# Expert weights as rows from DRAM in a one-core vision tower, and slice weights prepared on GpSimd

## The diff under test

Part one, the experts. The gate's weights, turned by TensorE, are copied as 16 rows (`gateT`), stored to DRAM, and read back eight times, each time two rows broadcast over 64 partitions each, into SBUF tiles that are free by then (`t1`, `etx`). `dispatch`, its selector `sel` and the high and low parts are gone. The weightings start in pair 4 rather than pair 2, with up to five in one pair, and read these tiles. Products of pairs 5 to 7 are no longer copied by ScalarE: VectorE reads them in PSUM. The gate's matmuls stand behind `up(0)` rather than `up(1)`, and the first gating steps ahead of `hidden(0)`. Part two, layer 0: the slice weights are scaled and split on GpSimd, 1/temp is made earlier, and three clock-keeping products stand before the first attention's mixing.

```diff
+        gateT = sb("gateT", [E, T])
+        gate_rows = nc.dram_tensor("gate_rows", [E, T], F32, kind="Internal").ap()
...
+        GATED = 1
+        GROUP_OF = (0, 0, 1, 1, 1, 2, 2, 2)
+        WEIGHTED = {4: ((), (0, 1)), 5: ((2, 3, 4), (5, 6)), 6: ((7, 8), (9,)), 7: ((10, 11), ())}
+        def wide(j):
+            return t1[:, j, :] if j < HH else etx[:, :, :, :, :].rearrange("p s h a n -> p (s h a n)")[:, (j - HH) * T:(j - HH + 1) * T]
...
+            sp.wait_ge(s["d_sb"], 2)
+            sp.dma_start(gate_rows, gateT[:, :]).then_inc(s["d_sb"], 16)
+            sp.wait_ge(s["d_sb"], 2 + 16)
+            for j in range(PAIRS):
+                sp.dma_start(wide(j), gate_rows[2 * j:2 * j + 2, :].unsqueeze(1).to_broadcast([2, D, T])).then_inc(s[f"wide{GROUP_OF[j]}"], 16)
...
             def keep_product(j, i):
                 act.wait_ge(s["e_down"], 2 * j + i + 1)
-                if j >= PRODUCTS:
-                    act.wait_ge(s["e_w"], 2 * (j - PRODUCTS) + i + 1)
-                evac(product[:, 2 * (j % PRODUCTS) + i, :], bank[6 + i][:, 0:HALF]).then_inc(s["e_y"], 1)
+                evac(product[:, 2 * j + i, :], bank[6 + i][:, 0:HALF]).then_inc(s["e_y"], 1)
...
-                if j == GATED + 1:
-                    act.wait_ge(s["d_ps"], 1)
-                    act.wait_ge(s["d_zero"], 3)
-                    evac(dispT[0:D, 0:NT // 2 * R], bank[5][0:D, 0:NT // 2 * R]).then_inc(s["d_sb"], 1)
...
-                    if j >= 2 and u < 2:
+                    if 2 <= j < PRODUCTS + 2 and u < 2:
                         keep_product(j - 2, u)
-            for j in (PAIRS - 2, PAIRS - 1):
-                for i in range(2):
-                    keep_product(j, i)
+                    if j == GATED + 1 and u == 0:
+                        act.wait_ge(s["d_ps"], 1)
+                        nc.scalar.activation(gateT[:, 0:NT // 2 * R], bank[5][0:E, 0:NT // 2 * R], ACT.Copy, scale=0.5).then_inc(s["d_sb"], 1)
...
+            nc.gpsimd.tensor_tensor(ws[:, :, :], ws[:, :, :], rtemp[:, :].unsqueeze(2).to_broadcast([128, H, S]), ALU.mult).then_inc(s["ws_sb"], 1)
+            pool.wait_ge(s["ws_sb"], 2)
+            nc.gpsimd.tensor_copy(wsh[:, :, :], ws[:, :, :]).then_inc(s["ws_sb"], 1)
+            pool.wait_ge(s["ws_sb"], 3)
+            nc.gpsimd.tensor_tensor(wsl[:, :, :], ws[:, :, :], wsh[:, :, :].bitcast(F32), ALU.subtract).then_inc(s["ws_sb"], 1)
...
-            nc.vector.tensor_tensor(ws[:, :, :], ws[:, :, :], rtemp[:, :].unsqueeze(2).to_broadcast([128, H, S]), ALU.mult).then_inc(s["ws_sb"], 1)
             mask_attention()
-            cp(wsh[:, :, :], ws[:, :, :]).then_inc(s["ws_sb"], 1)
-            nc.vector.tensor_tensor(wsl[:, :, :], ws[:, :, :], wsh[:, :, :].bitcast(F32), ALU.subtract).then_inc(s["ws_sb"], 1)
...
             split_first()
             dve.wait_ge(s["ln_ps"], 6)
+            rest_turned(6)
             split_rest()
-            rest_turned(6)
...
-            hidden(0)
-            hidden(1)
             dve.wait_ge(s["g_ps"], 1)
...
             step(nc.vector.tensor_reduce(gr[:, :], gc[:, :, :], AX_X, ALU.max))
-            hidden(2)
+            hidden(0)
+            hidden(1)
...
-            hidden(6)
-            step(nc.vector.tensor_tensor(gw[:, :, :], gc[:, :, :], gs1[:, :, :], ALU.add))
-            dve.wait_ge(s["d_zero"], 2)
-            step(nc.vector.tensor_copy(gsplit[:, :, 0:E], gw[:, :, :]))
-            nc.vector.tensor_tensor(gsplit[:, :, LOW:LOW + E], gw[:, :, :], gsplit[:, :, 0:E].bitcast(F32), ALU.subtract).then_inc(s["g_disp"], 1)
+            hidden(5)
+            nc.vector.tensor_tensor(gw[:, :, :], gc[:, :, :], gs1[:, :, :], ALU.add).then_inc(s["g_disp"], 1)
...
             def weighted(d):
-                dve.wait_ge(s["e_y"], d + 1)
-                dve.wait_ge(s["db_ps"], d + 1)
+                j, i = divmod(d, 2)
+                dve.wait_ge(s[f"wide{GROUP_OF[j]}"], 16 * wide_loads(GROUP_OF[j]))
+                if j < PRODUCTS:
+                    dve.wait_ge(s["e_y"], d + 1)
+                    values = product[:, d, :]
+                else:
+                    dve.wait_ge(s["e_down"], d + 1)
+                    values = bank[6 + i][:, 0:HALF]
                 if d >= SHARES:
                     dve.wait_ge(s["e_acc"], d - SHARES + 1)
-                nc.vector.tensor_tensor(share[:, d % SHARES, :], product[:, d % (2 * PRODUCTS), :], bank[spread_bank(d)][:, 0:HALF], ALU.mult).then_inc(s["e_w"], 1)
+                nc.vector.tensor_tensor(share[:, d % SHARES, :], values, wide(j)[:, i * HALF:(i + 1) * HALF], ALU.mult).then_inc(s["e_w"], 1)
...
             pe.wait_ge(s["ao_bias"], 1)
+            keep_clock(2, 3)
...
                     if j >= 1:
-                        pe.wait_ge(s["e_y"], 2 * (j - 1) + i + 1)
+                        pe.wait_ge(s["e_y"] if j - 1 < PRODUCTS else s["e_w"], 2 * (j - 1) + i + 1)
...
-            def dispatch(d):
...
-                mm_(bank[spread_bank(d)][:, 0:HALF], sel[:, 2 * j:2 * j + 2, :].rearrange("p e d -> p (e d)"),
-                    dispT[:, i * HALF:(i + 1) * HALF]).then_inc(s["db_ps"], 1)
```

More of the change, by code:

```diff
@@ L44, in vit_tower_kernel @@
     assert D == SL and S == 64 and B * HP == P and HW <= SL and B == 2 * GH * (NT - 1) + 2 and HID == P and C == 3
-    LOW = 32
     NORM_FILL = (4, 8, 6, 6)
@@ L138, in vit_tower_kernel @@
         rev = sb("rev", [P, E])
-        pick = sb("pick", [128, E])
-        sel = sb("sel", [128, E, D], F32R)
         twin = sb("twin", [128, D])
@@ L228, in vit_tower_kernel @@
         gth = sb("gth", [P, NT])
-        gsplit = sb("gsplit", [P, NT, D], F32R)
-        dispT = sb("dispT", [128, T], F32R)
+        gateT = sb("gateT", [E, T])
+        gate_rows = nc.dram_tensor("gate_rows", [E, T], F32, kind="Internal").ap()
         total = sb("total", [128, TP])
@@ L253, in vit_tower_kernel @@
             warm tokwT_ps tokwT_sb re_even re_odd pix_ps pix_even pix_odd tok_ps h_upd
-            wT_ps wT_sb ab_ps ab_sb pick gram_ps gram_even gram_odd ws_ps ws_sb rt wvo_ps wvo_sb vo_ps vo_hi vo_sb l1_ps l1_sb
+            wT_ps wT_sb ab_ps ab_sb gram_ps gram_even gram_odd ws_ps ws_sb rt wvo_ps wvo_sb vo_ps vo_hi vo_sb l1_ps l1_sb
             ln_st ln_mv ln_cen ln_std ln_rstd ln_xn ln_ps ln_xT
@@ L260, in vit_tower_kernel @@
             t_ps t_sb
-            w_hi w_lo x_hi x_hi_last x_lo g_ps g_sub g_exp g_step g_disp d_zero sel d_ps d_sb e1_ps e2_ps db_ps e_silu e_hid e_down e_y e_w e_acc e_fin h_turned h_sum
+            w_hi w_lo x_hi x_hi_last x_lo g_ps g_sub g_exp g_step g_disp wide0 wide1 wide2 twin d_ps d_sb e1_ps e2_ps e_silu e_hid e_down e_y e_w e_acc e_fin h_turned h_sum
             e_turn e_act e_dve stored""".split()
@@ L322, in col, with weighted_at, wide_loads @@
             return v.rearrange("(n a) -> n a", a=1)
[L325 to L334, removed]
+        GATED = 1
+        GROUP_OF = (0, 0, 1, 1, 1, 2, 2, 2)
+        WEIGHTED = {4: ((), (0, 1)), 5: ((2, 3, 4), (5, 6)), 6: ((7, 8), (9,)), 7: ((10, 11), ())}
+        assert len(GROUP_OF) == PAIRS
+        def weighted_at(j, place):
+            return WEIGHTED[j][place] if j in WEIGHTED else ()
+        def wide(j):
+            return t1[:, j, :] if j < HH else etx[:, :, :, :, :].rearrange("p s h a n -> p (s h a n)")[:, (j - HH) * T:(j - HH + 1) * T]
+        def wide_loads(group):
+            return GROUP_OF.count(group)
         xv = x.rearrange("b c (hp i) w -> c b hp (i w)", hp=HP)
@@ L771, in masked_values @@
                                             imgmask[:, :].unsqueeze(2).to_broadcast([P, GH, D]), ALU.mult)
-            pool.wait_ge(s["pick"], 2)
-            nc.gpsimd.tensor_copy(sel[:, :, :], pick[:, :].unsqueeze(2).to_broadcast([128, E, D])).then_inc(s["sel"], 1)
-            nc.gpsimd.tensor_tensor(twin[:, :], ident[:, 0:D], ident[:, D:2 * D], ALU.add).then_inc(s["sel"], 1)
+            nc.gpsimd.tensor_tensor(twin[:, :], ident[:, 0:D], ident[:, D:2 * D], ALU.add).then_inc(s["twin"], 1)
             pool.wait_ge(s["v_sb"], 1)
@@ L793, in _ @@
             nc.gpsimd.memset(xn[:, :, D - 1:D], 1.0).then_inc(s["x_one"], 1)
+            pool.wait_ge(s["rt"], 2)
+            pool.wait_ge(s["ws_sb"], 1)
+            nc.gpsimd.tensor_tensor(ws[:, :, :], ws[:, :, :], rtemp[:, :].unsqueeze(2).to_broadcast([128, H, S]), ALU.mult).then_inc(s["ws_sb"], 1)
[3 more added lines that the diff above has]
+            nc.gpsimd.tensor_tensor(wsl[:, :, :], ws[:, :, :], wsh[:, :, :].bitcast(F32), ALU.subtract).then_inc(s["ws_sb"], 1)
             pool.wait_ge(s["h_upd"], 2)
@@ L868, in _ @@
             dve.wait_ge(s["ident"], 2)
-            nc.vector.tensor_tensor(pick[:, :], ident[:, 0:E], ident[:, LOW:LOW + E], ALU.add).then_inc(s["pick"], 1)
-            dve.wait_ge(s["pick"], 1)
-            nc.vector.tensor_scalar(pick[:, :], pick[:, :], 0.5, None, ALU.mult).then_inc(s["pick"], 1)
             nc.vector.tensor_scalar(negid[:, :], ident[:, :], -1.0, None, ALU.mult).then_inc(s["negid"], 1)
```

(52 more changed lines are left out.)

## What the kernel has to compute

```python
# layer 0: linear attention, then slice attention whose logits are scaled by 1/temp
slice_weights = softmax((x_mid @ W_slice + b_slice) / clip(temperature, 0.1, 5.0))
# layer 1: every one of 16 experts for every token, weighted by a top-2 gate
probs = softmax(x @ gate_w + gate_b)
top_probs, top_idx = top_k(probs, 2); top_probs = top_probs / sum(top_probs)
dispatch = sum(one_hot(top_idx, 16) * top_probs[..., None], axis=-2)
hidden = silu(x @ w1[e]) * (x @ w2[e])          # HIDDEN = 128
out = sum_e (hidden @ w3[e]) * dispatch[..., e]
```

## Where the time went without the edit

| | |
|---|---|
| median of 3 runs | 162.32 us (162.19 to 165.32) |
| the profiled execution, its own time | 162.37 us |
| its span in the trace | 160.6 us |
| granted TensorE clock, mean | 0.989 |
| busy share: PE / PEld / DVE / ACT / POOL | 90 / 72 / 69 / 54 / 43 % |

### One profiled run, no edit

One profiled execution on the slowest core, in us unless ns is written; L12 is line 12 of the kernel. 1 busy time (PEld: TensorE's weight loads), 2 busy tenths in 40 slices (PEclk: granted clock), 3 DMA queues, 4 the chain that ended last, 5 costly groups with the idle time before them and its releaser, 6 DMA issues.

```text
span 160.6 us, 5770 instructions
## 1 busy us (share of the span) xinstructions
PE 144.8 (90%) x2366; PEld 116.3 (72%) x2366; DVE 110.5 (69%) x306; ACT 87.2 (54%) x205; POOL 68.5 (43%) x146
## 2 busy tenths in 40 slices
PE   7799999989998868999999999999978789999981
PEld 7488878888467555876878788878867558777741
DVE  4423588887872895997988857765487876677651
ACT  3251844207459685787686775572256335554621
POOL 6876029226574639494672861120000003333420
PEclk9999999959999999999999999999999999999999
DMA  3921021999200000000000000000000000000001
GB/s 116 300 69 42 15 52 26 201 205 219 42 0 0 4 4 0 4 4 0 4 4 4 6 4 0 4 6 4 0 4 0 0 0 2 4 0 0 0 4 35
DMA packets 10221, 5.58 MB, mean 35 GB/s; under 512 B 5138, under 2 KB 9234, under 8 KB 10196
## 3 DMA queue, kind: packets, MB, share of 16 engines
q1 hardware_dynamic: 10144, 5.21, 14.3%
q10 hardware_dynamic: 52, 0.01, 0.0%
HBM read 5.08 MB, written 0.14 MB: 32 GB/s over the span
## 4 chain that ended last, share of the span: by engine, by line
PE 59%; DVE 21%; ACT 11%; issue 4%; DMA 2%; POOL 1%; DVEq 0%; ACTq 0%; POOLq 0%
PE bank L1304 51%; PE bank L1311 5%; DVE umax L1131 3%; PE bank L1308 2%; DMA region<-in_x_dram 2%; DVE smax L1075 2%; ACT etx L396 2%; ACT L405 2%; DVE usum L1144 2%; ACT region L565 1%; DVE stats L974 1%; ACT fe L589 1%; DVE sexp L1081 1%; DVE region L1227 1%; DVE ssum L1086 1%
## 5 line engine op out<-in xcount | busy, mean ns | idle before, releaser
L859 POOL TENSOR_TENSOR total<-total,fe 128x272 f32<-128x272 f32 x12 | 9.3, 771 | 39.0 <-DVE fe L1280 39.0
L675 ACT ACTIVATE region<-bank 128x272 f32<-128x272 f32 x32 | 12.4, 403 | 10.6 <-PE bank L1304 10.6
L1227 DVE TENSOR_TENSOR region<-region,bank 128x272 f32<-128x272 f32 x32 | 13.5, 437 | 4.1 <-ACT region L675 2.5
L830 POOL TENSOR_TENSOR etx<-etx,urec 128x272 f32<-128x272 f32 x16 | 10.4, 653 | 10.5 <-DVE urec L1146 10.5
L565 ACT ACTIVATE region<-bank,imgmask 128x512 f32<-128x512 f32 (+1 forms) x17 | 11.4, 684 | 3.7 <-PE bank L1304 3.7
L1144 DVE TENSOR_REDUCE usum<-fe 128x8 f32<-128x512 f32 x16 | 10.8, 676 | 3.6 <-ACT fe L589 3.1
L1131 DVE TENSOR_REDUCE umax<-bank 128x8 fp32r<-128x512 f32 x16 | 10.7, 666 | 3.3 <-PE bank L1304 3.1
L1304 PEld LDWEIGHTS bank<-sn,region 64*64 64x64 f32 x512 | 9.6, 134 | 4.2 <-issue 2.6
L1304 PE MATMUL bank<-sn,region 64*64 64x64 f32 x512 | 11.7, 224 | 0.5 <-ACT fe L589 0.3
L396 ACT ACTIVATE region<-bank 128x272 f32<-128x272 f32 (+1 forms) x19 | 8.3, 434 | 6.6 <-PE bank L1311 4.3
L820 POOL TENSOR_TENSOR sw<-sexp,srec 128x512 f32<-128x512 f32 x6 | 6.3, 1044 | 11.6 <-DVE srec L1088 11.6
(11 more groups left out here) (280 smaller groups left out, 382.5 us busy)
## 6 DMA issues: line engine op xcount, KB each, us to landing
w<-in_L_ffn_w_dram SPq DMA_DIRECT2D x5, 512.0 KB, 9.0
region<-in_x_dram SPq DMA_DIRECT2D x6, 256.0 KB, 4.3
region<-in_L_tok_W_dram SPq DMA_DIRECT2D x1, 192.0 KB, 3.4
wfx_a<-in_L_ffn_W_fx_dram SPq DMA_DIRECT2D x1, 128.0 KB
wx_a<-in_L_ffn_W_x_dram SPq DMA_DIRECT2D x1, 128.0 KB
wout<-in_L_ffn_W_out_dram SPq DMA_DIRECT2D x1, 128.0 KB, 2.3
out_dram<-xn SPq DMA_DIRECT2D x2, 64.0 KB, 1.7
wv<-in_L_ffn_W_v_dram SPq DMA_DIRECT2D x2, 16.0 KB
```

The costliest lines, as they stand in the source:

```text
L675: nc.scalar.activation(silu[:, n % SILUS, :], bank[2 * n % RING][:, 0:HALF], ACT.Silu).then_inc(s["e_silu"], 1)
L830: nc.gpsimd.tensor_tensor(mine, mine, urec[:, t % 2, p, :].unsqueeze(2).unsqueeze(3).to_broadcast([128, H, 2, N]), ALU.mult).then_inc(s["u ...
L859: nc.gpsimd.tensor_tensor(mine, mine, share[:, d % SHARES, :], ALU.add).then_inc(s["e_acc"], 1)
L1227: nc.vector.tensor_tensor(hid[:, n % HIDS, :], silu[:, n % SILUS, :], bank[(2 * n + 1) % RING][:, 0:HALF], ALU.mult).then_inc(s["e_hid"], 1)
```

## On the chip

The kernel now needs 19.6% more time.

| | before | after |
|---|---|---|
| median | 162.31 us | 193.87 us (193.09 to 195.21, 4 runs) |
| ratio to before | | 1.196 (95% interval 1.186 to 1.206) |
| the profiled execution | 162.37 us | 193.09 us, span 191.4 |
| granted TensorE clock, mean | 0.989 | 0.907 |
| busy share PE / DVE / ACT / POOL | 90 / 69 / 54 / 43 % | 77 / 57 / 45 / 36 % |

What follows compares the result with a forecast made beforehand. TensorE was taken to bound the experts, behind VectorE's gating steps, with TensorE's half clock in the first attention's mixing also counting. Terms -0.4 - 0.9 - 1.5 + 0.9 - 0.2 = -2.1 us gave 160.2 us, range 158.7 to 161.9.

Steps and rivals of the forecast that it cites:

- the price of the loads: Gate rows read back from DRAM: 278 KB each at 200 to 300 GB/s, groups at about 137.5 and 140.5, about in time.
- The way to the other side: Store and broadcast reads late by some 4 us, stopping VectorE, then TensorE: 164 us; slower was given 0.05.
- The steady experts: Expert pairs after gating: -1.5 us for spreads, +0.9 for pair 5, -0.2 at the end.
- the spreads that go: TensorE up to the last pair: sixteen spreads of about 0.12 us each fall away, -1.5 us.
- a pair in which VectorE has nine products: Pair 5: five weightings beside four hidden products take 3.9 us against TensorE's about 3.1, +0.9 us, not regained in pair 6.
- -0.2 at the end: After the last products: ScalarE's copies go (-0.4 us), down(7) waits for weightings (+0.2 us).
- Gating: Before the turned gate weights: two splits and two hidden products leave the path, ready at about 129.6, not 130.5, -0.9 us.
- First attention: Layer 0: mixing starts no earlier, but at full clock after three clock-keeping products costing about 0.7 us, -0.4 us.

## Review

### Why the prediction was wrong

It forecast 160.2 us, a small gain, and the kernel took 193.87 (162.31 before). The main cause of the outcome: each of the eight loads that bring the gate's rows back from DRAM, two rows broadcast to 64 partitions each, was carried by two of the 16 DMA engines, as its slowest dimension is 2. The loads ran at 51 GB/s with a DMA share of 0.13, and VectorE waited 31.2 us for them. With the same bytes from the same source, as sixteen loads of one row broadcast to 64 partitions, the kernel took 161.09 us and the loads ran at 206 GB/s. With loads of other rows in two blocks that lie apart it took 194.7 us at 51 GB/s, and in four blocks 173.29 us at 103 GB/s.

The Trainium skill states this in "DMA: Bandwidth & Descriptors", section "Why a DMA increments its semaphore by 16 and not by 1": the engines of a load are the largest number up to 16 that divides the slowest dimension, other than 1, of both access patterns. The runs agree: a dimension of 2 gave a share of 0.13, one of 4 gave 0.26, which is two and four of 16 engines. One of 64 gave 0.62, with loads issued one behind the other every 0.65 us; what kept it below 1 was not tested.

Point by point:

- **The step that failed: the price of the loads.** The prediction took 200 to 300 GB/s from the load phases of the kernel before, so that the first two groups would land at about 137.5 and 140.5 us. The experts' weights `w1` and `w2`, which load there at 201 to 219 GB/s, have 64 rows as their slowest dimension; these loads had 2. Each 272 KB took 5.3 us, not the 0.9 to 1.4 of those rates, and the weightings of the first group began at 148.55, of the second at 165.0, of the last at 181.3. The rate was taken over without asking whether the shape was the same.
- **The way to the other side was named and sized far too small.** It had the store and the loads late by some 4 us, giving 164 us. The mechanism was right (a weighting that waits stops the hidden products behind it, and TensorE behind these); the waits were eight times as long, 31.2 us.
- **The steady experts.** The sum was -1.5 us for the spreads that go, +0.9 for a pair in which VectorE has nine products, -0.2 at the end: -0.8. With the loads in rows of 64 and the first part of the change alone, the stretch from the turned gate weights to the last weighting took 24.11 us, against 25.47 before: -1.36. The gain was undersized, and it lies elsewhere than forecast. Up to the last pair, where the terms -1.5 and +0.9 stood, the two kernels need nearly the same (18.36 and 18.41 us): pairs 2 to 5 gain 1.03 us, and pair 6 gives 1.02 back, in which TensorE waits for hidden products that stand behind weightings. Ten weightings took 0.66 us on average there instead of the 0.44 that the sum used. From the last pair on it took 5.75 us instead of 7.06, so -1.31 where -0.2 was forecast; how that splits between the copies and the last spreads that are gone is not separated.
- **Gating.** Forecast -0.9. From the first expert product to the turned weights: 9.49 us before, 8.73 in the changed kernel, so -0.76. This held, nearly.
- **First attention.** Forecast -0.4 from the full clock in the mixing; measured +0.45 us (10.48 against 10.03 from `vexp` to the residual). The mixing did gain in that execution (21 products in 0.85 us at full clock instead of 1.40), but the three clock-keeping products took 0.94 us and not 0.7, and in one traced execution, with the loads in rows of 64, the granted clock was 0.50 in the mixing in spite of them, and it took 1.43 us. What was missed: the two small operations that make 1/temp were moved beside GpSimd's memset of 2.16 us, where an operation on 8 columns took 1.72 us instead of 0.155 and held the statistics behind it. With these two moved behind the statistics, the clip of the temperature took 0.10 us and the stretch 9.69 us, 0.34 less than before. That the memset is what held it up is argued from the clip's being busy and not idle, and from its end 0.03 us behind the memset's; the memset itself was not moved.
- **The rest of the change.** Without the slow loads it is a gain: 161.09 us with all of it, ratio 0.986 (0.978 to 0.994) to before, and 160.27 with the first part alone, 0.983 (0.975 to 0.991). The three stretches above add up to -1.67 us, where the sum had -2.1. So without the loads the forecast would have come close, in part by luck, as the miss of the first attention (+0.45 for -0.4) and that of the last pair (-1.31 for -0.2) have opposite signs. How much of the difference between 161.09 and 160.27 us belongs to layer 0 stays open to some tenths, since the kernel before itself spread from 162.32 to 164.97 us on that chip; the trace gives 0.32 us (10.48 less 10.16). The whole change with fast loads and the clip moved took 161.23 us in the median and 159.88 at best. So the total does not say which of the variants is the best.

### What to carry to other kernels

Before a load is priced by the rate of others, look at the slowest dimension of both of its sides: a broadcast of a few rows has the few rows there. Splitting it into loads of one row over many partitions costs an issue each and gave four times the rate here (206 GB/s instead of 51). A DMA share that stands at two or four sixteenths (0.13, 0.26) at a steady rate, while weightings wait for the loads, is how it showed in these profiles. And when an operation is moved, look at what GpSimd does at the new place, however small the operation is.

### What the runs showed of the hardware

- DMA rate against the slowest dimension, for 2,176-byte rows into SBUF: 51 GB/s at 2, 103 at 4, 206 at 64 with 16 loads of 136 KB, and 279 with two contiguous blocks of 64 rows, which can be taken as 128 rows.
- Many partitions reading one freshly written row of 2,176 bytes did not slow the loads: 206 GB/s.
- VectorE beside GpSimd: a clip of 128x8 took 1.72 us while GpSimd filled a tile, and 0.10 us later; a product of 128x272 with both operands in SBUF took 1.03 us when it started during an addition of GpSimd and 0.43 with GpSimd idle; with one operand in PSUM it took 0.434 on average in the kernel with loads of 64 rows and the first part alone. The Trainium skill ("SBUF — State Buffer", section "SBUF: two separate sides") tells of a port pair that the two share and that one of them locks for a whole instruction, on VectorE's side in a two-port mode, or with two inputs in SBUF while GpSimd's operation reads SBUF. The trace agrees in that the clip ended 0.03 us behind the memset, and the product of 1.03 us 0.29 us behind GpSimd's addition; in which mode the clip ran, no run shows.
- TensorE's clock: after VectorE and TensorE had stood idle for the first group of loads (TensorE 7.41 us), the granted clock was 0.50 (1.2 GHz) from 146 to 166 us, and `down` of one pair took 2.08 us there instead of 1.14.
